# Two of ten score tiles keep their two terms apart and are accumulated on TensorE

## The edit

The last two of the ten tiles (a = 8 and a = 9) keep their two terms in buffers of their own. GpSimd writes both terms of tile 9 and the second term of tile 8, and adds nothing; VectorE no longer adds tile 8; TensorE multiplies the two extra terms as an 11th and a 12th matmul of each block, with the same `xd` tiles. GpSimd's two waits between its operations for one head go. `second` (one buffer) becomes `apart` (three times two).

```diff
-    scaled, second = free.take(B, N), free.take(B * N)
+    scaled, apart = free.take(B, N), free.take(3, 2, B * N)
...
             def second_half(n, three, part):
                 dve.wait_ge(s.sc_half, 2 * n + part + 1)
-                for a in parts[part]:
+                for a in [a for a in parts[part] if a < shared - 1]:
                     last = dve.scalar_tensor_tensor(out=left[:, three, a, :], in0=t.xs_flat[:, Q0 + 2 * a + 1, :],
...
                 a = shared
-                for k, out in ((0, left[:, three, a, :]), (1, second)):
-                    pool.tensor_tensor(out, t.xs_flat[:, Q0 + 2 * a + k, :],
-                                       t.g[:, 2 * a + k, ds(n, 1)].to_broadcast([P, B * N]), ALU.mult).then_inc(s.sc_pool, 1)
-                pool.wait_ge(s.sc_pool, 3 * n + 2)
-                pool.tensor_tensor(left[:, three, a, :], left[:, three, a, :], second, ALU.add).then_inc(s.sc_pool, 1)
-                pool.wait_ge(s.sc_pool, 3 * n + 3)
+                for k, out in ((2 * a, left[:, three, a, :]), (2 * a + 1, apart[:, three, 0, :]), (2 * a - 1, apart[:, three, 1, :])):
+                    pool.tensor_tensor(out, t.xs_flat[:, Q0 + k, :], t.g[:, k, ds(n, 1)].to_broadcast([P, B * N]), ALU.mult) \
+                        .then_inc(s.sc_pool, 1)
...
                 for a in range(tiles):
-                    mm = pe.matmul(m.ps[b][:, 0:N], left[:, three, a, b * N:(b + 1) * N], t.xd[:, a, b, :],
-                                   start=(a == 0), stop=(a == tiles - 1))
+                    pe.matmul(m.ps[b][:, 0:N], left[:, three, a, b * N:(b + 1) * N], t.xd[:, a, b, :], start=(a == 0), stop=False)
+                for k in range(2):
+                    mm = pe.matmul(m.ps[b][:, 0:N], apart[:, three, k, b * N:(b + 1) * N], t.xd[:, shared - k, b, :],
+                                   start=False, stop=(k == 1))
                 mm.then_inc(s.sc_raw, 1)
```

## What the kernel has to compute

```python
k = _fno_layer(xn, Kcw, Ksw, Hs, Ws)
q = _fno_layer(xn, Qcw, Qsw, Hs, Ws)
...
scores = jnp.einsum('bntk,bnsk->bnts', qf, kf) / (np.float32(np.sqrt(Hs * Ws)) * temperature)
p_attn = jax.nn.softmax(scores, axis=-1)
av = jnp.einsum('bnts,bnsk->bntk', p_attn, vf)
```

## Baseline

| what | us |
| --- | --- |
| median of 3 runs (2381.46 to 2386.14) | 2385.57 |
| the profiled execution | 2379.5 |
| its span | 2377.7 |
| VectorE busy in the span | 1671.5 |
| TensorE matmuls busy in the span | 1851.4 |
| GpSimd busy in the span | 595.9 |

### Its profile

The page is one execution under the profiler, slowest core; times in us unless marked ns, Lnnn a source line. Parts: engine busy times, 40 slices in busy tenths (PEclk is TensorE's granted clock), DMA queues, the critical chain, the costliest instruction groups (busy, mean ns, idle before and its releaser), DMA issues. The chain is left out here.

```text
span 2377.7 us, 51544 instructions
## 1 busy us (share of the span) xinstructions
PE 1851.4 (78%) x14100; PEld 1386.1 (58%) x14100; DVE 1671.5 (70%) x4126; ACT 1558.8 (66%) x3843; POOL 595.9 (25%) x653
## 2 busy tenths in 40 slices
PE   3999638677778999999979699000878887689898
PEld 2666427677766999999557477000346633246643
DVE  5777787799966888887445477776568388357446
ACT  2777413377778888887757487764766564576776
POOL 1555241155520000000600000033246421136411
PEclk9999869799999999999989799555999999799999
DMA  4000100300000000000000011432212133222057
GB/s 160 1 0 0 55 0 0 142 1 0 0 1 0 1 0 0 0 0 1 0 1 0 14 66 62 128 97 64 111 75 84 49 124 124 82 88 89 30 181 243
DMA packets 65010, 123.37 MB, mean 52 GB/s; under 512 B 10673, under 2 KB 13745, under 8 KB 63281
## 3 DMA queue, kind: packets, MB, share of 16 engines
q1 hardware_dynamic: 60624, 121.51, 14.7%
q10 hardware_dynamic: 4320, 1.09, 0.2%
HBM read 63.85 MB, written 58.72 MB: 52 GB/s over the span
## 5 line engine op out<-in xcount | busy, mean ns | idle before, releaser
L1369 PE MATMUL bank<-l_pt,X 128*128 128x128 f32 x2176 | 265.7, 275 | 0.0
L1303 DVE SCALAR_TENSOR_TENSOR X<-X 128x256 f32<-128x256 f32 x544 | 227.2, 479 | 45.8 <-ACT X L1332 45.7
L1369 PEld LDWEIGHTS bank<-l_pt,X 128*128 128x128 f32 x2176 | 254.3, 192 | 0.0
L1332 ACT ACTIVATE X<-X 128x256 f32 (+1 forms) x544 | 231.9, 500 | 3.3 <-PEq L1184 3.3
L1482 ACT ACTIVATE l_q<-X,l_pt 128x128 f32 (+1 forms) x384 | 157.2, 482 | 31.9 <-POOL l_q L1736 20.6
L1119 PE MATMUL bank<-X,l_q 128*128 128x128 f32 x1280 | 158.3, 280 | 12.6 <-DVE l_q L1040 10.5
L1119 PEld LDWEIGHTS bank<-X,l_q 128*128 128x128 f32 x1280 | 149.7, 194 | 15.4 <-DVE l_q L1040 10.8
L1411 POOL TENSOR_TENSOR Y<-Y,X 128x512 f32 x32 | 39.9, 1267 | 465.3 <-ACT X L1446 465.3
L1040 DVE SCALAR_TENSOR_TENSOR l_q<-X,l_q 128x256 f32<-128x256 f32 x288 | 148.1, 576 | 3.3 <-ACT l_q L1145 3.3
L2115 PE MATMUL bank<-l_ws_parts,l_pj_high 64*128 64x256 f32 x1024 | 126.7, 307 | 29.6 <-POOL l_pj_low L2100 13.3
L1358 PE MATMUL bank<-c_eye,X 128*128 128x128 f32 x1088 | 142.9, 275 | 5.6 <-DVE X L1303 5.6
(11 more groups left out here) (307 smaller groups left out, 5101.8 us busy)
## 6 DMA issues: line engine op xcount, KB each, us to landing
chunks_kept<-l_nz_x SPq DMA_DIRECT2D x64, 256.0 KB, 2.0
gates_kept<-l_pj_g SPq DMA_DIRECT2D x64, 256.0 KB, 2.0
l_ot_x<-chunks_kept SPq DMA_DIRECT2D x64, 256.0 KB, 3.4
l_ot_g<-gates_kept SPq DMA_DIRECT2D x64, 256.0 KB, 3.8
X<-in_x SPq DMA_DIRECT2D x4, 2048.0 KB, 14.4
x_kept<-Y SPq DMA_DIRECT2D x8, 1024.0 KB, 10.6
chunks_kept<-l_q SPq DMA_DIRECT2D x32, 256.0 KB, 2.0
l_q<-chunks_kept SPq DMA_DIRECT2D x32, 256.0 KB, 2.6
```

The source lines that it names most:

```text
L1303: last = dve.scalar_tensor_tensor(out=values[:, g % 2, n, :], in0=t.xs_flat[:, ds(2 * p + 1, 1), :].rearrange("p a n -> p (a n)"), scalar= ...
L1332: ins = act.activation(values[:, g % 2, n, :], t.xs_flat[:, ds(2 * p, 1), :].rearrange("p a n -> p (a n)"), ACT.Identity, scale=t.v[:, ds( ...
L1369: mm = pe.matmul(m.ps[4 + 2 * par + b][:, 0:N], v_sb[:, g % 2, b, n * P:(n + 1) * P], t.pt[:, b, 4 * g + n, :], start=(g == 0 and n == 0), ...
```

## Expected

VectorE set the loop's pace, but phase A would now wait for TensorE's longer block: a head from 6.56 to about 6.85 us, 0.3 more, times 32 about 9 us, so 2385.6 becomes about 2394 us, range 2384 to 2401.

## On the chip

Run time stayed within half a per cent, up by 0.42%.

| | before | after |
| --- | --- | --- |
| median, us (6 runs each) | 2385.86 | 2394.28 |
| lowest to highest, us | 2381.46 to 2387.26 | 2393.24 to 2395.77 |
| ratio, 95% interval | 1 | 1.0042 [1.0032, 1.0052] |
| span of the profiled execution, us | 2377.7 | 2394.0 |
| first to last `maximum` (L1049) in it, us | 209.3 | 219.9 |

The kernel became 8.4 us slower. The two profiled executions lie further apart, 16.3 us. Of that 10.6 us are in the heads' loop; the other 5.7 us are in stages that the change does not touch, and the profiled execution of before (2379.5 us) was faster than any of the six timed ones, while that of after (2395.77 us) was the slowest of its six.

The account below looks back on a forecast made before the run.

Parts of the forecast that it names:

- VectorE set the pace, and its saving is lost: Heads' loop: VectorE busy 58.22 of 60 us; 0.42 us a head saved in phase A becomes idle waiting for TensorE.
- The longer block of scores: TensorE, each block of scores: two more matmuls, four instructions, lengthen it from 2.40 to about 2.88 us.
- Phase A grows by 0.3 us in each head: First to second maximum of a head: waiting for TensorE's block, from 2.98 us to 3.3 us.
- the signal: End of phase A: an estimated 0.1 us between the block's end at 3.18 us and the second maximum.
- Phase B stays at 3.58 us beside GpSimd: Second maximum to next head: four sums beside GpSimd keep their time, the block fits within; no change from 3.58 us.
- GpSimd's part is an even trade: GpSimd, each head: an addition is traded for a multiplication of about equal length.
- The other side, a phase B free of collisions at about 2377 us: Phase B's sums at 0.42 us, phase 3.0, head 6.3, kernel about 2377 us; faster by over 0.2% had 0.16.

## Looking back

### Why the prediction was right in its time and partly wrong in its reasons

**The main cause of the measured outcome.** The two extra matmuls in each block of scores (the products that TensorE adds up for one image of a head) cost more than the change saves on VectorE. A head falls into two phases: phase A from VectorE's maximum of image 0 to that of image 1, phase B from there to the next head. The longer block makes VectorE wait at the end of phase A, and the longer phase A moves GpSimd's work against phase B, where GpSimd then holds up three of VectorE's four sums (the additions of a tile's second term) in place of two. Phase B has most of the cost, 0.31 of the 0.39 us by which a head grew on average. Added alone to the kernel before, with the work of VectorE and GpSimd as it was, they made it slower by the ratio 1.0065 [1.0042, 1.0087]; the change without them was faster, 0.998 [0.997, 0.999]. The whole change gave 1.0042 [1.0032, 1.0052].

**VectorE set the pace, and its saving is lost: right.** VectorE was busy 58.22 of 60 us before. The forecast said that the sum taken out of phase A would only turn into a wait for TensorE. Measured in one head: the sums there take 1.67 us and not 2.09, and VectorE then waits 0.54 us for the last matmul of the block. Over the loop it waited 19.8 us for TensorE ahead of a maximum, against 5.2 us before.

**The longer block of scores: right in size.** The forecast had 2.88 us for the 24 instructions of a block from 2.40 us for 20. In the trace the block runs from 564.98 to 567.83, 2.85 us.

**Phase A grows by 0.3 us in each head: mis-sized.** In the steady part of the loop it grew by 0.21 us in two heads of three, to 3.19 us, and fell by 0.06 in the third, which makes 0.12 a head; the averages over 23 heads, 3.01 and 3.10, give 0.08, as one odd phase of 3.76 us is in the first. The forecast had added an estimated 0.1 us for the signal on top of a start 0.30 us into the phase; measured, the end of the block at 567.83 and the maximum at 567.87 lie 0.04 us apart. In the third head VectorE itself came 0.2 us late after a turn of its loop, so the transpose ahead of the block had begun before the phase did, and the block started 0.04 us into the phase and not 0.30. The forecast's sum was also rounded down: 0.3 us times 32 heads is 9.6 us, and it had about 9.

**Phase B stays at 3.58 us beside GpSimd: this is the step that failed.** It was read from one head, the shortest of a pattern of three (3.58, 3.84 and 3.66 us), and assumed fixed. Its average went from 3.67 to 3.97 us, and that is 0.31 of the 0.39 us by which a head grew. In both kernels a sum of VectorE takes 0.47 or 0.48 us alone and 0.83 to 1.05 when an operation of GpSimd is in the way; two of four were held up before, and three in two heads of three after. GpSimd's chain of operations starts 3.15 us after the start of phase A in both kernels, as it waits for a copy by ScalarE, so that the longer phase A left it 0.2 us earlier in phase B, and it met one more sum. The third head of the pattern shows it within the kernel after: its phase A is 2.93 us, GpSimd starts 0.22 us into phase B and not 0.04 ahead of it, two sums are held up, and phase B is 3.69 us against 4.03 and 4.29 in the other two. With all work of the change kept and GpSimd's start moved to about 0.9 us into phase B, phase B fell back to 3.69 us and the kernel to the ratio 1.0016 [1.0006, 1.0026]. The Trainium skill, in "SBUF — State Buffer", section "SBUF: two separate sides", says that a VectorE operation with two inputs in SBUF and a GpSimd operation that reads SBUF exclude each other for a whole instruction, the one that starts first going first. In the order of service the trace agrees for starts that lie apart: a sum that began 0.13 us after an operation of GpSimd took 0.95 us, and a multiplication of GpSimd that began 0.06 to 0.07 us after a sum left that sum at 0.47 us and itself showed 0.88 us, against 0.61 where it was not held up. Where the two starts lie within 0.04 us of each other by the records, the sum was the one held up (1.04 and 0.91 us), though its record starts first; the records can't settle the order there. Nor do they show a full exclusion: that sum of 0.95 us ended 0.28 us after the record of the GpSimd operation that it met (511.39 + 0.95 against 511.26 + 0.80), where a sum alone takes 0.47.

**GpSimd's part is an even trade: nearly right.** An addition became a multiplication of about equal length. But with the third multiplication cut to 2 of 256 columns phase B was 3.79 us on average in place of 3.97, so it does have a part in it. That kernel's ratio, 1.0031 [1.0021, 1.0041], overlaps the interval of the whole change. The third multiplication isn't needed for the longer phase B: with the matmuls alone, and GpSimd's old addition, phase B was 3.95 us.

**The other side, a phase B free of collisions at about 2377 us: did not come.** GpSimd did shift against VectorE, as that scenario asked, but into more collisions, not fewer. It is of note that the change without the matmuls also had a long phase B, 3.92 us: after a phase A of 2.70 us GpSimd starts 0.40 to 0.57 us into nearly every phase B, and three sums were held up there as well.

**Why the time was met all the same.** The forecast was 0.3 us a head in phase A and nothing in phase B; measured were 0.08 and 0.31. The two errors offset each other, and that was luck: 9 us forecast, 8.4 measured, 10.6 in the loop of the profiled executions. The forecast had the origin right, TensorE's longer block, and was wrong in where most of the cost appears.

**What stays open.** The rule by which a given shift leads to two or three collisions was read from the timelines and was tested at one deliberate shift only. Starts of a sum and of an operation of GpSimd that lay 0.04 and 0.07 us apart had opposite outcomes, so small shifts can't be forecast from these records. The phases' averages come from one profiled execution of each kernel. The timed ratios come in the same order, but the interval of the whole change overlaps that of the matmuls alone and that of the small third multiplication, and the latter overlaps that of GpSimd started later.

### What to carry to other kernels

Before work is moved from a full engine to one with idle time, look at what waits for the second engine's block, from its start to its end: TensorE was busy 79% of a stretch of 60 us in the loop and still set a phase as soon as its block grew by 0.45 us. Where VectorE and GpSimd both work on SBUF, count the collisions in the timeline with each instruction by itself. They depend on where in the cycle GpSimd starts, and a change elsewhere shifts that start, so the length of such a stretch can't be taken as fixed. A single added wait on GpSimd gave back about 60% of the loss by the two ratios, 1.0016 in place of 1.0042.

### What the runs showed of the hardware

The more of VectorE's sums meet an operation of GpSimd, the longer they take: four sums of 128 x 256 float32 took 1.67 us with none held up, 2.39 to 2.61 with two and 2.70 to 2.96 with three. VectorE's scaling of the probabilities (L1059, 128 x 128, one input in SBUF) took 0.45 us beside a full multiplication of GpSimd and 0.28 beside the one cut to 2 columns. The maximum's first step (L1049), which has one input in a bank and one in SBUF, showed 0.332 to 0.349 us in all 64 cases of the kernel after, also in the phases in which GpSimd had begun 0.04 us ahead of it. Less VectorE work (the change without the matmuls, one sum of nine fewer) gave only 0.2%: phase A fell to 2.70 us, but in phase B a third sum was held up, and it rose from 3.67 to 3.92.
